# Two heads of attention scores: low parts over all 128 rows, and a different operand read with a stride

## The chip, the cores and the metric

The kernel runs on one core of one Trainium2 chip. The metric is the device time of the whole program in microseconds (us), the median of three runs.

## The reference

The input `x` (8 batches x 1024 nodes x 64 channels) passes four blocks, each of the form `x = x + block(relu(layernorm(x)), adj)`: a graph convolution with node-wise weights, a degree-normalised graph product, a graph attention network, and two graph products with dense weights. The change touches the third block only. Its core, for each of 8 heads and each of 8 batches (h is x after layernorm and relu):

```python
def gat_layer(x, graph, W, b):
    h = x @ W
    s = jnp.einsum('bnd,bmd->bnm', h, h) * graph
    s = jnp.where(s == 0.0, NEG_INF, s)
    a = jax.nn.softmax(s, axis=2)
    return jnp.einsum('bnm,bmd->bnd', a, h) + b
heads = jax.vmap(lambda W, b: gat_layer(flow_x, graph, W, b))(Wh, bh)
cat = jnp.moveaxis(heads, 0, 2).reshape(B, N, H * D)
x = jax.nn.leaky_relu(cat, negative_slope=0.01)
out = gat_layer(x, graph, W_out, b_out)
```

So there are 64 passes (8 batches x 8 heads), and each has a 1024 x 1024 score matrix that is masked, put through a softmax and multiplied by the values. A last attention layer (`gat_layer` with `W_out`) follows with one pass a batch.

## The kernel before, in words

Function `heads` does the 64 passes, from about 477 us to 2344 us of the span. A score matrix is `x M x^T` with a 64 x 64 matrix M per head. Its products are made in fp32r, and precision is kept by splitting both factors in a high and a low part. `batch_x` holds x and -x side by side, so that the transposed `xx` has x in rows 0 to 63 and -x in rows 64 to 127; ScalarE writes its high part `xx_h` (L1207), VectorE the low part `xx_l` (L1329). `make_u` (L1070, L1071) multiplies by M; ScalarE writes the high part `u_high2` (L1178), and VectorE writes `att.u` (L1298), which holds minus the high part in rows 0 to 63 and the low part minus the sign in rows 64 to 127, so that one 128-row product gives (high + low) times `xx_h`.

A pass works on 8 score tiles (j = 0 to 7) of 128 nodes x 1024 neighbours. For each tile TensorE does, in an order written out by hand in `head_pair`:

- `scores` of the tile three ahead: two 128x512 halves into the PSUM tile `s_ps`. Each half gets one sweep over all 128 rows with `xx_h` (L1118, two instructions). The products with `xx_l` contract 64 rows only: the left half uses rows 0 to 63 of `att.u` (L1119), the right half rows 64 to 127 of `u_high2` (L1121). The order is L1118, L1118, L1119, L1121;
- `att.turn`: eight 128x128 transposes of the finished exponents (L950);
- at every odd tile `att.mix_values`: eight sweeps of 512 columns by 64 output rows, the products of values and probabilities (L960), into `o_ps`;
- and once or twice a pass `head_out` (L1078, at j = 0 and 5), `make_u` (L1070 and L1071, at j = 2 and 3) and `project` (L1085, after j = 7).

VectorE multiplies the scores by the adjacency out of PSUM (L970), masks zeros (L975, L980), and twice a pass runs `normalise` (L1306), which multiplies the mixed sums `o_ps` by the inverse softmax sums `rinv_rows` into `o_norm`. ScalarE takes the exponents (L993), copies the transposes out of PSUM (L1003), adds biases (L1185, L1187), and once a pass `keep_part` (L1193) copies the projected half-pass out of PSUM. GpSimd adds and copies small things; SyncE spreads the inverse sums over the partitions through DRAM (L1093, L1096): in `rinv_rows` they lie in the order (n j), j = 0 to 3 fastest, while `o_ps` has the order (j n). `normalise` therefore reads `rinv_rows` with a stride of four elements.

The engines are coupled by semaphores. TensorE may write score tile g when VectorE has read tile g - 2 (`s_used`), may transpose a tile when its exponents are there (`exp_ok`), and `misc`, one PSUM bank, goes round between `turn_x`, `make_u`, `head_out` and `project` by `misc_ok` and `misc_used`. At each new batch `turn_x` (L1063) and the copies after it stand in the way of the next scores.

The output attention of the last layer uses a general `Attention.scores` (L932 on): per half one sweep over 128 rows with `xx_h` (L939) and one over 128 rows with `xx_l` (L940).

Of the kernel before, what the change touches and what calls it, by code (L numbers as in the profile page):

```python
# [7 lines left out]
ALU = mybir.AluOpType  # L8
ACT = mybir.ActivationFunctionType
AX = mybir.AxisListType  # L10

P = 128
# [31 lines left out]
def build_kernel(nc, x, adj, emb, l0_w, l0_b, l1_w, wh, bh, w_out, b_out, l3_w, out):  # L44
    B, N, C = x.shape
# [4 lines left out]
    HN = N // 2  # L50
# [3 lines left out]
    with ExitStack() as whole:  # L54
        def sb(name, shape, dt=F32, ctx=whole):
            return ctx.enter_context(nc.sbuf_tensor(name, shape, dt))
# [951 lines left out]
        def heads(proj):  # L1008
# [8 lines left out]
            with ExitStack() as ctx:  # L1017
                att = Attention(ctx, "h", 2)
                batch_x = sb("batch_x", [P, T, 2, C], ctx=ctx)
                u_high2 = sb("u_high2", [P, 2, N], F32R, ctx=ctx)  # L1020
# [5 lines left out]
                o_norm = sb("o_norm", [P, 2, HN], ctx=ctx)  # L1026
                rinv_rows = sb("rinv_rows", [P, 2, HN], ctx=ctx)
                rinv_line = nc.dram_tensor("rinv_line", (2, HN), F32, kind="Internal").ap()
                positive = sb("positive", [P, HN], ctx=ctx)
                part = sb("part", [P, HN], ctx=ctx)  # L1030
# [6 lines left out]
                misc, misc_ok, misc_used = att.misc, att.misc_ok, att.misc_used  # L1037
# [9 lines left out]
                def base(b, i, s):  # L1047
                    return 4 + PER_BATCH * b + 2 + 2 * USES * i + USES * s

                def xx_use(b):  # L1050
                    return 4 + PER_BATCH * b
# [5 lines left out]
                def turn_x(pe, use, count):  # L1057

                    pe.wait_ge(batch_ok, count)
                    for k in range(2):  # L1060
                        pe.wait_ge(misc_used, use + k + 1)
                        for m in range(4):
                            ins = nc.tensor.transpose(misc[:, m * P:(m + 1) * P],  # L1063
                                                      batch_x[:, 4 * k + m].rearrange("p k c -> p (k c)"), ident[:])
                        ins.then_inc(misc_ok, 1)

                def make_u(pe, use, k, xx, count):
                    pe.wait_ge(m_ok, count)
                    pe.wait_ge(misc_used, use + 1)
                    nc.tensor.matmul(misc[:], m_now[:], att.xx_h[:, xx, halves(k)], start=True, stop=False)  # L1070
                    nc.tensor.matmul(misc[:], m_now[:], att.xx_l[:, xx, halves(k)], start=False, stop=True)\  # L1071
                        .then_inc(misc_ok, 1)

                def head_out(pe, slot, p, at, half):
                    pe.wait_ge(w_ok, p + 1)
                    pe.wait_ge(att.av_used, 2 * p + half + 1)
                    pe.wait_ge(misc_used, at + CAT[half] + 1)
                    nc.tensor.matmul(misc[:], w_now[:, slot, 0:HID], o_norm[:, half], start=True, stop=True)\  # L1078
                        .then_inc(misc_ok, 1)
# [18 lines left out]
                @block.sync  # L1098
                def _(sp):
                    sp.wait_ge(att.start_ok, 5)  # L1100
                    sp.wait_ge(zeroed, 5)
                    with sp.Fori(0, PASSES // 2) as i:
                        for s in range(2):
                            p = 2 * i + s
                            spread(sp, 1 - s, 1, 2 * p + 1, 2 * p + 1, p + 1)
                            spread(sp, s, 0, 2 * p + 2, 2 * p + 1, p + 1)
                    p = PASSES
                    spread(sp, 1, 1, 2 * p + 1, 2 * p + 1, p + 1)
                    sp.wait_ge(rows_ok[0], 16 * p + 1)
                    sp.wait_ge(rows_ok[1], 16 * p + 16)  # L1110

                def scores(pe, slot, xx, j, g):

                    js, left, right = slice(j * P, (j + 1) * P), slice(0, HN), slice(HN, N)
                    s_ps = att.s_ps[j % 2]
                    pe.wait_ge(att.s_used, g + 1)
                    for hs in (left, right):
                        nc.tensor.matmul(s_ps[:, hs], att.u[:, slot, js], att.xx_h[:, xx, hs], start=True, stop=False)  # L1118
                    nc.tensor.matmul(s_ps[:, left], att.u[0:C, slot, js], att.xx_l[0:C, xx, left], start=False,  # L1119
                                     stop=True)  # L1120
                    nc.tensor.matmul(s_ps[:, right], u_high2[C:P, slot, js], att.xx_l[C:P, xx, right], start=False,  # L1121
                                     stop=True).then_inc(att.s_ok, 1)

                @block.tensor
                def _(pe):
                    turn_x(pe, 0, 1)
                    for k in range(2):
                        make_u(pe, 2 + k, k, 0, 1)
                    pe.wait_ge(misc_used, 5)
                    for j in range(3):  # L1130
                        scores(pe, 0, 0, j, j)
                    pe.wait_ge(att.start_ok, 5)
                    def head_pair(b, c, i, last):

                        for s in range(2):
                            p = H * b + 2 * i + s
                            at = base(b, i, s)
                            xx_next = 1 - c if s and last else c
                            for j in range(T):
                                g = T * p + j  # L1140
                                if j < 5:
                                    scores(pe, s, c, j + 3, g + 3)
                                else:
                                    scores(pe, 1 - s, xx_next, j - 5, g + 3)
                                att.turn(pe, j, g)
                                for quarter in (j % 4 - 1, j % 4) if j % 2 else ():
                                    if j < 4:
                                        att.mix_values(pe, 1 - s, 1, quarter, 2 * p, T * p - 1)
                                    else:
                                        if quarter == 0:  # L1150
                                            pe.wait_ge(values_ok, p + 1)
                                        att.mix_values(pe, s, 0, quarter, 2 * p + 1, T * p + 3)
                                if j in (0, 5):
                                    head_out(pe, 1 - s, p, at, j // 5)
                                elif j in (2, 3):
                                    make_u(pe, at + U[j - 2], j - 2, xx_next, p + 2)
                                if j == 7:
                                    project(pe, p, at, w_now[:, 1 - s, HID + 2:])

                    with pe.Fori(0, B // 2) as pair:  # L1160
                        for c in range(2):
                            b = 2 * pair + c
                            turn_x(pe, xx_use(b), b + 2)
                            with pe.Fori(0, H // 2 - 1) as i:
                                head_pair(b, c, i, False)
                            head_pair(b, c, H // 2 - 1, True)

                    p, at = PASSES, xx_use(B)
                    for quarter in range(4):
                        att.mix_values(pe, 1, 1, quarter, 2 * p, T * p - 1)  # L1170
                    for half in range(2):
                        head_out(pe, 1, p, at + half - CAT[half], half)
                    project(pe, p, at + 2 - PROJ, w_now[:, 1, HID + 2:])
# [16 lines left out]
                def keep_part(a, p, use):  # L1190
                    a.wait_ge(proj_ok, p + 1)
                    a.wait_ge(misc_ok, use + 1)
                    nc.scalar.activation(part[:], misc[:], ACT.Copy).then_inc(misc_used, 1)  # L1193

                @block.scalar
                def _(a):
# [30 lines left out]
                    for half in range(2):  # L1227
                        add_bias(a, 1, p, at + half, half)
                    keep_part(a, p, at + 2)


# [70 lines left out]
                def normalise(v, p, half):  # L1302

                    v.wait_ge(att.av_ok, 2 * p + half + 1)
                    v.wait_ge(rows_ok[half], 16 * p + (16 if half else 1))
                    nc.vector.tensor_tensor(o_norm[:, half].rearrange("p (j n) -> p j n", j=4),  # L1306
                                            att.o_ps[:].rearrange("p (j n) -> p j n", j=4),
                                            rinv_rows[:, half].rearrange("p (n j) -> p j n", j=4), ALU.mult)\
                        .then_inc(att.av_used, 1)

                @block.vector
# [314 lines left out]
```

## Time and profile before

| | us |
|---|---|
| median of three runs | 2786.02 |
| runs, lowest to highest | 2784.11 to 2786.12 |
| the profiled execution | 2789.05 |
| its span, first to last instruction | 2787.3 |

| engine | busy us | share of the span |
|---|---|---|
| TensorE, matmuls | 2537.6 | 91% |
| TensorE, weight loads | 1520.0 | 55% |
| VectorE | 2268.5 | 81% |
| ScalarE | 1906.1 | 68% |
| GpSimd | 489.8 | 18% |

These shares are means over stages with different limits; the changed code runs in two thirds of the span, so the rows further below are taken from inside that stage. A matmul's own duration includes the way through the array, which overlaps with the next one's; the cost of a matmul in a stream is the distance from its start to the next start.

### The profile page before, as it was taken

How to read it: one execution, taken by the hardware profiler on the slowest of the kernel's cores; microseconds unless marked ns; L12 is line 12 of the kernel's file. 1: busy time of each engine (PE TensorE's matmuls, PEld its weight loads, DVE VectorE, ACT ScalarE, POOL GpSimd, SP SyncE). 2: the span in 40 equal slices, each digit the busy share in tenths (PEclk: the TensorE clock that was granted, in tenths of full speed). 3: DMA queues.
4: the chain of work that ended last, by engine and by line, in shares of the span. 5: the costliest groups of instructions: out<-in, count | busy, mean ns of one | idle time of the engine just before them, and what ended most of it. 6: DMA issues, size and time to landing. Idle time of an engine off the chain costs nothing. (4 is left out here: it accounts for less than half of the span.)

```text
span 2787.3 us, 45402 instructions
## 1 busy us (share of the span) xinstructions
PE 2537.6 (91%) x13382; PEld 1520.0 (55%) x13382; DVE 2268.5 (81%) x3383; ACT 1906.1 (68%) x3548; POOL 489.8 (18%) x555
## 2 busy tenths in 40 slices
PE   5989864999999899999989999999999997999499
PEld 4779853455455455455545545545554553555278
DVE  4245555999899899899989989989998996999722
ACT  4346541778678688777868868777786875777443
POOL 1036611111111111111111111121111112000100
PEclk9989976999999999999999999999999998999799
DMA  4000000011010001000000101000010011000001
GB/s 109 0 16 0 0 0 31 16 23 19 16 19 19 17 19 23 16 20 19 19 16 19 23 16 19 19 16 19 19 23 16 19 19 42 1 0 0 0 0 30
DMA packets 63786, 50.07 MB, mean 18 GB/s; under 512 B 44376, under 2 KB 45920, under 8 KB 63456
## 3 DMA queue, kind: packets, MB, share of 16 engines
q1 hardware_dynamic: 63712, 48.98, 8.2%
q8 instruction: 59, 0.97, 0.2%
q14 instruction: 15, 0.12, 0.0%
HBM read 44.51 MB, written 4.46 MB: 18 GB/s over the span
## 5 line engine op out<-in xcount | busy, mean ns | idle before, releaser
L993 ACT ACTIVATE scoreh<-scoreh,lowh 128x1024 f32<-128x1024 f32 x513 | 589.9, 1150 | 213.2 <-DVE lowh L980 213.2
L970 DVE TENSOR_TENSOR scoreh<-s_psh,adjs 128x1024 f32<-128x1024 f32 x514 | 625.1, 1216 | 49.5 <-PE s_psh L1121 49.5
L980 DVE CUSTOM_DVE_ANT_0 scoreh<-scoreh,zeroh 128x1024 f32<-128x1024 f32 x513 | 640.8, 1249 | 0.0
L1003 ACT ACTIVATE prob_th<-turnedh 128x512 f32<-128x512 f32 x1024 | 550.8, 591 | 34.1 <-PE turnedh L950 34.1
L950 PE MATMUL turnedh<-ident,scoreh 128*128 128x128 f32 x4096 | 568.6, 283 | 0.0
L950 PEld LDWEIGHTS turnedh<-ident,scoreh 128*128 128x128 f32 x4096 | 446.3, 143 | 128.2 <-issue 97.0
L960 PE MATMUL o_psh<-prob_th,valuesh 128*64 128x512 f32 x2064 | 499.8, 605 | 0.2 <-DVE o_norm L1306 0.2
L1118 PE MATMUL s_psh<-xx_hh,uh 128*128 128x512 f32 x1030 | 409.5, 479 | 1.5 <-DVE uh L1298 1.5
L975 DVE TENSOR_SCALAR zeroh<-scoreh 128x1024 f32<-128x1024 f32 x514 | 353.8, 688 | 0.1
L1235 POOL TENSOR_TENSOR cat<-cat,positive 128x512 f32<-128x512 f32 x130 | 166.8, 1283 | 822.5 <-ACT positive L1187 822.5
L1118 PEld LDWEIGHTS s_psh<-xx_hh,uh 128*128 128x128 f32 x1030 | 178.5, 193 | 177.2 <-issue 159.8
L1121 PE MATMUL s_psh<-xx_lh,u_high 64*128 64x512 f32 x515 | 261.3, 507 | 0.0
L1119 PE MATMUL s_psh<-xx_lh,uh 64*128 64x512 f32 x515 | 259.9, 505 | 0.0
L960 PEld LDWEIGHTS o_psh<-prob_th,valuesh 128*64 128x64 f32 x2064 | 125.5, 136 | 192.2 <-issue 190.4
L1119 PEld LDWEIGHTS s_psh<-xx_lh,uh 64*128 64x128 f32 x515 | 95.9, 186 | 192.7 <-issue 192.7
L1078 PE MATMUL misch<-o_norm,w_now 128*128 128x512 f32 x260 | 148.6, 655 | 27.3 <-DVE o_norm L1306 27.3
L1306 DVE TENSOR_TENSOR o_norm<-o_psh,rinv_rows 128x512 f32<-128x512 f32 x130 | 142.5, 1096 | 6.9 <-DMA rinv_rows<-rinv_line 5.5
L1178 ACT ACTIVATE u_high<-misch 128x512 fp32r<-128x512 f32 x130 | 78.3, 603 | 88.6 <-PE misch L1071 88.6
L1284 POOL CAST m_now<-m_split 128x128 fp32r x64 | 36.2, 565 | 543.2 <-PE misch L1071 543.2
L386 PE MATMUL turned<-ident,rows 128*128 128x128 f32 x320 | 49.1, 309 | 82.3 <-ACT rows L425 82.3
L693 ACT ACTIVATE scaled<-prod,emb_t 128x128 f32<-128x128 f32 x256 | 73.1, 371 | 68.3 <-PE prod L774 59.2
L1185 ACT ACTIVATE cat<-misch,w_now 128x512 f32<-128x512 f32 x130 | 89.3, 687 | 32.0 <-PE misch L1078 32.0
(212 smaller groups left out, 3967.4 us busy)
## 6 DMA issues: line engine op xcount, KB each, us to landing
rinv_rows<-rinv_line SPq DMA_DIRECT2D x129, 256.0 KB, 4.0
adjs<-in_adj SPq DMA_DIRECT2D x8, 512.0 KB, 7.0
rinv_line<-rinvh SPq DMA_DIRECT2D x129, 2.0 KB, 1.4
res<-in_x SPq DMA_DIRECT2D x8, 256.0 KB, 4.9
res_kept<-res SPq DMA_DIRECT2D x1, 2048.0 KB, 6.4
res_again<-res_kept SPq DMA_DIRECT2D x1, 2048.0 KB, 7.6
out<-res_again SPq DMA_DIRECT2D x8, 256.0 KB, 2.6
w_heads<-in_L_gnn_Wh SPq DMA_DIRECT2D x2, 256.0 KB
```

The lines of the kernel that those rows point to most:

```text
L950: ins = nc.tensor.transpose(self.turned[k][:, m * P:(m + 1) * P], self.score[:, j % 4, c:c + P], ident[:])
L960: ins = nc.tensor.matmul(self.o_ps[(m % 2) * C:(m % 2 + 1) * C, :], self.values[:, slot, m, :], self.prob_t[:, half, m, :], start=(m < 2), ...
L970: nc.vector.tensor_tensor(self.score[:, j % 4, :], self.s_ps[j % 2][:], adjs[:, j, :], ALU.mult)\
L975: nc.vector.tensor_scalar(self.zero[:, j % 2, :], self.score[:, j % 4, :], 0.0, -NEG_INF, ALU.is_equal, ALU.mult).then_inc(self.zero_ok, 1)
L980: nc.vector.tensor_tensor_reduce(self.score[:, j % 4, :], self.score[:, j % 4, :], self.zero[:, j % 2, :], 1.0, 3.0e38, ALU.add, ALU.min, ...
L993: nc.scalar.activation(self.score[:, j % 4, :], self.score[:, j % 4, :], ACT.Exp, scale=-1.0, bias=self.low[:, slot, j:j + 1], accum_out=s ...
L1003: nc.scalar.activation(self.prob_t[:, j // 4, 4 * k:4 * k + 4, (j % 4) * P:(j % 4 + 1) * P], self.turned[k][:].rearrange("p (m n) -> p m n ...
L1078: nc.tensor.matmul(misc[:], w_now[:, slot, 0:HID], o_norm[:, half], start=True, stop=True)\
L1118: nc.tensor.matmul(s_ps[:, hs], att.u[:, slot, js], att.xx_h[:, xx, hs], start=True, stop=False)
L1119: nc.tensor.matmul(s_ps[:, left], att.u[0:C, slot, js], att.xx_l[0:C, xx, left], start=False, stop=True)
L1121: nc.tensor.matmul(s_ps[:, right], u_high2[C:P, slot, js], att.xx_l[C:P, xx, right], start=False, stop=True).then_inc(att.s_ok, 1)
L1235: nc.gpsimd.tensor_tensor(cat[:, halves(half)], cat[:, halves(half)], positive[:], ALU.add)\
```

## The change

Three edits. `heads` drops its own `scores` and calls `att.scores`, which contracts all 128 rows with `xx_l` too and goes half by half: four 128-row sweeps of 512 columns (`xx_h`, `xx_l`, `xx_h`, `xx_l`). `normalise` writes `o_norm` in the order (n j), reads `rinv_rows` contiguously, and reads `o_ps` in PSUM with a stride of 128 elements in the innermost loop of four. What follows (`head_out`, `cat`, `project`) works on that order unseen, and `keep_part` restores the old order: it reads `misc` in PSUM with a stride of four elements and writes `part` contiguously.

```diff
-                def scores(pe, slot, xx, j, g):
-                    js, left, right = slice(j * P, (j + 1) * P), slice(0, HN), slice(HN, N)
-                    s_ps = att.s_ps[j % 2]
-                    pe.wait_ge(att.s_used, g + 1)
-                    for hs in (left, right):
-                        nc.tensor.matmul(s_ps[:, hs], att.u[:, slot, js], att.xx_h[:, xx, hs], start=True, stop=False)
-                    nc.tensor.matmul(s_ps[:, left], att.u[0:C, slot, js], att.xx_l[0:C, xx, left], start=False,
-                                     stop=True)
-                    nc.tensor.matmul(s_ps[:, right], u_high2[C:P, slot, js], att.xx_l[C:P, xx, right], start=False,
-                                     stop=True).then_inc(att.s_ok, 1)
...
-                                    scores(pe, s, c, j + 3, g + 3)
+                                    att.scores(pe, s, c, j + 3, g + 3)
...
-                    nc.scalar.activation(part[:], misc[:], ACT.Copy).then_inc(misc_used, 1)
+                    nc.scalar.activation(part[:].rearrange("p (j n) -> p j n", j=4),
+                                         misc[:].rearrange("p (n j) -> p j n", j=4), ACT.Copy).then_inc(misc_used, 1)
...
-                    nc.vector.tensor_tensor(o_norm[:, half].rearrange("p (j n) -> p j n", j=4),
-                                            att.o_ps[:].rearrange("p (j n) -> p j n", j=4),
-                                            rinv_rows[:, half].rearrange("p (n j) -> p j n", j=4), ALU.mult)\
+                    nc.vector.tensor_tensor(o_norm[:, half].rearrange("p (n j) -> p n j", j=4),
+                                            att.o_ps[:].rearrange("p (j n) -> p n j", j=4),
+                                            rinv_rows[:, half].rearrange("p (n j) -> p n j", j=4), ALU.mult)\
                         .then_inc(att.av_used, 1)
```

The function that `heads` now calls was there before, for the output attention:

```python
def scores(self, pe, slot, xx, j, g):
    pe.wait_ge(self.s_used, g + 1)
    rows = self.u[:, slot, j * P:(j + 1) * P]
    for half in range(2):
        hs = slice(half * HN, (half + 1) * HN)
        nc.tensor.matmul(self.s_ps[j % 2][:, hs], rows, self.xx_h[:, xx, hs], start=True, stop=False)
        ins = nc.tensor.matmul(self.s_ps[j % 2][:, hs], rows, self.xx_l[:, xx, hs], start=False, stop=True)
    ins.then_inc(self.s_ok, 1)
```

## Rows read from the trace of the kernel before

**Rows 1.** Busy time of each engine in three successive passes: stretch, its length, engines.

```profile
core 0: us, PE busy (x) PEld busy (x) DVE busy (x) ACT busy (x) POOL busy (x), PEclk, DMA share, GB/s
1244.00:1271.35 27.35, 27.34 (x142) 14.25 (x140) 26.85 (x39) 21.99 (x41) 4.76 (x5) 1.00 0.09 19
...
1298.70:1326.05 27.35, 27.34 (x142) 14.25 (x140) 26.85 (x39) 21.99 (x41) 4.75 (x5) 1.00 0.11 19
```

**Rows 2.** Waits within one pass: total us, times, longest.

```profile
PEld s_psh L1119 <- issue: 2.9, 8, 0.4
...
DVE scoreh L970 <- PE s_psh L1121: 0.5, 1, 0.5
PEld turnedh L950 <- ACT prob_th L1003: 0.5, 2, 0.2
```

**Rows 3.** Timeline of TensorE, two score blocks and the second's end: start, duration.

```profile
1258.06 0.40 PE L1071 MATMUL misch<-xx_lh,m_now 128*128 128x512 f32 x1
1258.30 0.63 PE L1118 MATMUL s_psh<-xx_hh,uh 128*128 128x512 f32 x2
1258.86 0.49 PE L1119 MATMUL s_psh<-xx_lh,uh 64*128 64x512 f32 x1
...
1259.28 1.09 PE L950 MATMUL turnedh<-ident,scoreh 128*128 128x128 f32 x8
1260.13 0.71 PE L1118 MATMUL s_psh<-xx_hh,uh 128*128 128x512 f32 x2
1260.77 0.49 PE L1119 MATMUL s_psh<-xx_lh,uh 64*128 64x512 f32 x1
1260.78 0.49 PE L1121 MATMUL s_psh<-xx_lh,u_high 64*128 64x512 f32 x1
1261.20 1.09 PE L950 MATMUL turnedh<-ident,scoreh 128*128 128x128 f32 x8
```

**Rows 4.** Timeline of TensorE in the output attention, one score block of `Attention.scores`.

```profile
2492.69 0.47 PE L939 MATMUL s_pso<-xx_ho,uo 128*128 128x512 f32 x1
...
2493.00 0.39 PE L940 MATMUL s_pso<-xx_lo,uo 128*128 128x512 f32 x1
...
2493.23 0.40 PE L939 MATMUL s_pso<-xx_ho,uo 128*128 128x512 f32 x1
...
2493.46 0.40 PE L940 MATMUL s_pso<-xx_lo,uo 128*128 128x512 f32 x1
```

**Rows 5.** Timeline of TensorE in the last block: a 128-row sweep of 512, then transposes.

```profile
2727.25 0.39 PE L398 MATMUL total_ps<-y_low,cols_h 128*128 128x512 f32 x1
2727.47 0.39 PE L399 MATMUL total_ps<-y_high,cols_l 128*128 128x512 f32 x1
2727.70 1.03 PE L386 MATMUL turned<-ident,rows 128*128 128x128 f32 x8
```

**Rows 6.** Costliest groups: count, busy us, mean ns of one, idle before.

```profile
L1119 PE MATMUL s_psh<-xx_lh,uh 64*128 64x512 f32 x515 | 259.9, 505 | 0.0
...
L1306 DVE TENSOR_TENSOR o_norm<-o_psh,rinv_rows 128x512 f32<-128x512 f32 x130 | 142.5, 1096 | 6.9 <-DMA rinv_rows<-rinv_line 5.5
```

**Rows 7.** Lines 1329, 1193 and 1306: duration min/median/max; who waited for 1193 and 1306.

```profile
L1329 DVE TENSOR_TENSOR xx_lh<-misch,xx_hh x16: 691/692/693, 490.1 to 2106.4; 128x512 f32 x16
...
L1193 ACT ACTIVATE part<-misch x65: 597/598/600, 525.3 to 2343.8; 128x512 f32<-128x512 f32 x65
...
  PE misch L1063: 11.4, 7
...
  PE misch L1078: 27.3, 9
```

**Rows 8.** Busy time of each engine across one change of batch, columns as in rows 1.

```profile
716.00:755.00 39.00, 33.01 (x150) 17.47 (x148) 30.59 (x42) 23.47 (x43) 6.35 (x7) 0.87 0.06 14
```

**Rows 9.** Timeline of TensorE at one change of batch, with waits.

```profile
1180.27 0.66 PE L1063 MATMUL misch<-ident,batch_x 128*128 128x128 f32 x4 [0.69 <-ACT part L1193]
...
1189.77 1.22 PE L1078 MATMUL misch<-o_norm,w_now 128*128 128x512 f32 x1 [3.49 <-DVE o_norm L1306]
```

More of the change, by code:

```diff
@@ L1130, in _ @@
                     for j in range(3):
-                        scores(pe, 0, 0, j, j)
+                        att.scores(pe, 0, 0, j, j)
                     pe.wait_ge(att.start_ok, 5)
@@ L1141, in head_pair @@
                                 if j < 5:
-                                    scores(pe, s, c, j + 3, g + 3)
+                                    att.scores(pe, s, c, j + 3, g + 3)
                                 else:
-                                    scores(pe, 1 - s, xx_next, j - 5, g + 3)
+                                    att.scores(pe, 1 - s, xx_next, j - 5, g + 3)
                                 att.turn(pe, j, g)
```

## The prediction

> **What bounds the kernel now.** The page's shares (TensorE 91%, VectorE 81%) average over all stages, so I first cut the heads' stage into single passes with the view of busy time by stretch. A steady pass takes 27.35 us, again and again; TensorE is busy for 27.34 of it at a granted clock of 1.00, VectorE for 26.85, ScalarE for 21.99, GpSimd for 4.8 [rows 1]. There are 64 passes: the 64-row score sweep was issued 515 times, which is 3 at the start and 8 in each of 64 passes [rows 6].
>
> A busy TensorE proves little, since matmul durations overlap, so the second view is the list of waits within one pass. It has no wait of TensorE's matmuls on another engine; its weight loads wait twice for ScalarE, 0.5 us in all, beside what is put down to issue; VectorE waits once, 0.5 us, for scores [rows 2]. So TensorE sets the pace of a pass, and VectorE follows half a microsecond behind the limit. That second number matters: a VectorE that got more than 0.5 us of work more per pass would take over, and a TensorE that gets more than 0.5 us less will stand level with today's VectorE.
>
> The third view is the timeline of TensorE, read from start to start. A score block after transposes begins at 1260.13; its first 64-row sweep starts at 1260.77 and the next transposes at 1261.20: 0.64 + 0.43 = 1.07 us. A block after `make_u` runs 1258.30, 1258.86, 1259.28: 0.56 + 0.42 = 0.98 us [rows 3]. The two 64-row sweeps start 0.01 us apart, so they do run side by side. But two 128-row sweeps and then one slot for the pair would be three slots, and these blocks take longer than that.
>
> **Edit 1: four 128-row sweeps instead of two and a pair.** It removes two 64-row sweeps per tile and adds two 128-row ones, with two weight loads for two. The same function already runs in the output attention: sweeps start at 2492.69, 2493.00, 2493.23 and 2493.46, so 0.31 for the first after transposes and 0.23 for each of the next two [rows 4]. What is missing there is the distance from the last sweep to transposes, since another kind of product follows; the last block has it: 2727.47 to 2727.70, 0.23 [rows 5]. The new block after transposes is thus 0.31 + 3 x 0.23 = 1.00 us against 1.07, and after `make_u`, whose last sweep leads to the next at 0.24 [rows 3], it is 4 x 0.23 = 0.92 against 0.98. The blocks after `head_out`, `mix_values` and `project` share the same tail (the last three steps), so I give them the same gain. It is 0.06 to 0.07 a tile; I take 0.065. Why a pair costs more than two full sweeps: from the last L1118 to the pair and from the pair to the transposes the block spends, in the case after `make_u`, 0.98 - 0.23 = 0.75 us, where three sweeps need 0.69.
>
> The Trainium skill, page "TensorEngine Tiling (Array Packing)", section "Key Properties", states that a change of tiling mode drains TensorE. The 0.42 to 0.43 us from the pair to the transposes, against 0.23 from a full sweep to transposes, agrees with it [rows 3, 5]. The same page's section "Theoretical Speedup" gives up to 2x for a contraction of 64 rows or less, which speaks against this change; it is weighed as case D below.
>
> Per pass: 8 x 0.065 = 0.52 us, so TensorE needs 27.35 - 0.52 = 26.83 us. Over 64 passes that is 33.3 us, with the three starting tiles 33.5. The weight loads are covered by the 0.23 us sweeps, as they are in rows 4. Nothing is queued differently: the wait on `s_used` stays at the head of the block, and both halves are finished at the end of the block as before.
>
> **Edit 2: `normalise` reads PSUM with a stride, SBUF without.** It runs twice a pass at 1096 ns [rows 6]. The same engine with the same shapes, one operand in PSUM and both contiguous, takes 692 ns (line 1329) [rows 7]; so the present stride of four elements in SBUF costs 1096 - 692 = 404 ns. No row shows a strided read of PSUM. Lower bound: it is free, 692 ns, VectorE's pass 26.85 - 0.81 = 26.04 us. Upper bound: I allow it twice the step that the SBUF stride costs, 692 + 808 = 1500 ns, VectorE's pass 26.85 + 0.81 = 27.66 us. I take the lower end: the only stride cost that the trace shows belongs to the operand that becomes contiguous, and the row whose PSUM operand is nearest in kind is 692. On that choice the edit itself is worth nothing in a steady pass: VectorE isn't the bound, and TensorE's work hides it. If the cover is gone it costs: above 26.83 us VectorE is what is late next.
>
> **Edit 3: `keep_part` reads PSUM with a stride.** Now 598 ns, once a pass [rows 7]; by the same steps 598 to 1406 ns. ScalarE has 27.35 - 21.99 = 5.4 us free per pass, which covers either end. Only at a change of batch does TensorE wait for it directly [rows 9], 7 times [rows 7]: 0 to 5.7 us in all. I take 0.
>
> **The changes of batch.** Seven times, TensorE is busy for only 33.0 of 39 us at a lower mean clock (0.87) [rows 8], and waits 3.5 us for `o_norm` [rows 9]; 27.3 us in 9 waits over the kernel [rows 7]. `normalise` stands in that chain: 0.40 us less each would give back about 3 us. On the other side some 3 score blocks of each such pass lie within waits, and their gain (8 x 3 x 0.065, 1.6 us) is not seen. With edit 3 between 0 and +5.7, I set the sum of these at 0, plus or minus 4.
>
> **Sum.** Against the profiled execution: 2789.05 - 33.5 = 2755.5 us. The median of the runs lies 3.0 us under the profiled one, so the forecast is 2752.5 us.
>
> **The rivals.**
>
> Case A, the forecast: TensorE stays the bound at 26.83 us a pass, `normalise` gets shorter. 2746 to 2758.
>
> Case B: the strided PSUM read costs what the SBUF stride did, `normalise` stays at 1096 ns. VectorE then needs 26.85 and TensorE 26.83 us, and neither has room for the other's unevenness. VectorE's single wait of 0.5 us falls in the tiles after `project`; if half of it stays, a pass takes 27.1 us, if none, 26.85. The middle, 26.97, gives 64 x 0.38 = 24 us less than now, and `keep_part` at 0.4 us more in 7 changes of batch gives 3 back: 2765 us. For it: the trace's one stride read costs this much. Against it: that one is in SBUF. The Trainium skill speaks for this case: the page "PSUM — Partial Sum Buffer", section "Specifications (TRN2)", gives PSUM lines of 8 bytes and says that a non-contiguous access slows matmuls, and the page "SBUF — State Buffer" has the matching rule with 16-byte lines, with which the 404 ns agree; no run here yet shows the PSUM half for VectorE.
>
> Case C, the slower side: the strided PSUM read costs twice the step, 1500 ns. VectorE takes over in every pass; it decides from 1096 + 500 / 2 = 1346 ns on. At 27.66 us a pass: 64 x 0.31 = +20 us, with 3 us each from `o_norm` and `keep_part` at the changes of batch: 2812 us. Against it: no row shows a stride that costs more than 404 ns.
>
> Case D, slower too: the 0.43 us before the transposes belongs to the heads and not to the 64-row pair. Then the block is 0.31 + 0.23 + 0.23 + 0.43 = 1.20 against 1.07, 512 times 0.13: 2853 us. If the pair were just one slot of 0.23 us that becomes two, it would be 512 x 0.23 = +118 us, 2904 us. The Trainium skill's page "TensorEngine Tiling (Array Packing)" with its twofold speedup would have it so. Against both: the 0.43 is the same wherever ScalarE and VectorE stand at that moment [rows 3], and the measured blocks already hold the pair's true price.
>
> Case E: another coupling (misc, the spread of the inverse sums) eats the gain and less than 0.2% is left. About 0.2%, 5.6 us, is what a measurement of this kernel can tell from no change. Against it: the waits show no such wait near its limit.
>
> **How the numbers follow.** A 0.63, B 0.25, C 0.04, D 0.03, E 0.05. Faster by over 0.2%: A and B, 0.88. Within 0.2%: E, 0.05. Slower: C and D, 0.07. A and B hold 0.88, and their own spreads reach from 2746 (the changes of batch give 4 us and the step is 0.07 a tile) to 2768 (B with a pass near 27.03); both ends leave out C, D, E and a little of A and B.
>
> **What would show it right or wrong.** In the changed kernel a steady pass should take 26.8 to 26.9 us with TensorE busy throughout; a score block between transposes 1.00 us with sweeps 0.23 us apart and 0.23 us to the transposes; `normalise` near 0.69 us and VectorE idle for about 0.8 us a pass. `normalise` near 1.1 us with TensorE waiting for VectorE speaks for B, above 1.35 us for C. A distance of 0.4 us from the last sweep to the transposes speaks for D. The prediction is wrong if the pass is below 26.7 us, since no step above gives more, or if the block shrinks and the pass does not.

## The result

The changed kernel takes 2745.1 us (median of 4 runs, 2742.7 to 2745.5) against 2785.2 us before (4 runs): ratio 0.9854, 95% interval 0.9837 to 0.9872. The forecast was 2752.5 us with a range from 2746.0 us up: the direction was right and 33 of the 40 us were foreseen, but the time lies 0.9 us under the range. The profiled execution took 2745.49 us (before 2789.05), its span 2743.7 us.

**Busy time, changed kernel.** Two successive passes in the view of busy time by stretch, to be held against [rows 1]:

```profile
core 0: us, PE busy (x) PEld busy (x) DVE busy (x) ACT busy (x) POOL busy (x), PEclk, DMA share, GB/s
1225.30:1252.00 26.70, 26.58 (x140) 16.31 (x140) 26.28 (x39) 21.93 (x42) 5.03 (x5) 1.00 0.13 20
1252.00:1278.70 26.70, 26.59 (x140) 16.31 (x140) 26.26 (x39) 21.90 (x42) 4.99 (x5) 1.00 0.12 20
```

A steady pass, taken from one `project` (L1085) to the next, is 26.72 us; it was 27.35, and 26.83 was forecast. TensorE is no longer busy throughout. VectorE's busy time fell by 0.57 us where 0.81 was expected; the two `normalise` give 0.85 us, and the masking (L980) takes 1273 ns instead of 1249 in the mean, 8 times a pass.

**The score blocks.** Timeline of TensorE in the changed kernel, the counterpart of [rows 3]:

```profile
1239.31 0.39 PE L1071 MATMUL misch<-xx_lh,m_now 128*128 128x512 f32 x1
1239.54 0.40 PE L939 MATMUL s_psh<-xx_hh,uh 128*128 128x512 f32 x1
1239.77 0.40 PE L940 MATMUL s_psh<-xx_lh,uh 128*128 128x512 f32 x1
1240.01 0.39 PE L939 MATMUL s_psh<-xx_hh,uh 128*128 128x512 f32 x1
1240.23 0.39 PE L940 MATMUL s_psh<-xx_lh,uh 128*128 128x512 f32 x1
1240.46 1.04 PE L950 MATMUL turnedh<-ident,scoreh 128*128 128x128 f32 x8
1241.25 0.47 PE L939 MATMUL s_psh<-xx_hh,uh 128*128 128x512 f32 x1
1241.57 0.39 PE L940 MATMUL s_psh<-xx_lh,uh 128*128 128x512 f32 x1
1241.79 0.39 PE L939 MATMUL s_psh<-xx_hh,uh 128*128 128x512 f32 x1
1242.02 0.40 PE L940 MATMUL s_psh<-xx_lh,uh 128*128 128x512 f32 x1
```

After `make_u` the block takes 1239.54 to 1240.46, 0.92 us; after transposes the first step is 0.32 and the next two 0.22 and 0.23, as forecast. But look at the eight transposes: 1240.46 to 1241.25 is 0.79 us, and in [rows 3] the same eight took 1259.28 to 1260.13, 0.85 us. The forecast counted the block up to the first transpose and missed 0.06 us behind it.

**The strided reads.** The groups of L1295 (`normalise`, 1096 ns in [rows 6]) and L1181 (`keep_part`, 598 in [rows 7]), duration min/median/max:

```profile
L1295 DVE TENSOR_TENSOR o_norm<-o_psh,rinv_rows x130: 651/680/692, 495.2 to 2293.2; 128x512 f32<-128x512 f32 x130
...
L1181 ACT ACTIVATE part<-misch x65: 597/599/603, 523.9 to 2300.3; 128x512 f32<-128x512 f32 x65
```

At both strides tried, the read of PSUM costs nothing: 680 ns against the 692 ns of the contiguous subtraction, 599 against 598. That was case A's condition.

**A new wait.** The end of a pass in both kernels, first before, then changed (ScalarE, GpSimd and TensorE in the timeline):

```profile
1267.16 1.06 ACT L1003 ACTIVATE prob_th<-turnedh 128x512 f32<-128x512 f32 x2
...
1267.96 1.09 PE L950 MATMUL turnedh<-ident,scoreh 128*128 128x128 f32 x8
1268.12 0.69 ACT L1185 ACTIVATE cat<-misch,w_now 128x512 f32<-128x512 f32 x1
1268.68 0.70 ACT L1187 ACTIVATE positive<-misch,w_now 128x512 f32<-128x512 f32 x1
...
1268.98 1.94 PE L960 MATMUL o_psh<-prob_th,valuesh 128*64 128x512 f32 x8
...
1269.52 1.28 POOL L1235 TENSOR_TENSOR cat<-cat,positive 128x512 f32<-128x512 f32 x1 [10.24 <-ACT positive L1187]
...
1270.93 0.65 PE L1085 MATMUL misch<-cat,w_now 128*64 128x512 f32 x2
```

```profile
1247.09 1.15 ACT L993 ACTIVATE scoreh<-scoreh,lowh 128x1024 f32<-128x1024 f32 x1 [0.67 <-DVE lowh L980]
...
1248.24 1.06 ACT L1003 ACTIVATE prob_th<-turnedh 128x512 f32<-128x512 f32 x2
...
1248.87 0.90 PEld L950 LDWEIGHTS turnedh<-ident,scoreh 128*128 128x128 f32 x8 [0.36 <-ACT prob_th L1003]
...
1249.19 0.69 ACT L1173 ACTIVATE cat<-misch,w_now 128x512 f32<-128x512 f32 x1
1249.76 0.69 ACT L1175 ACTIVATE positive<-misch,w_now 128x512 f32<-128x512 f32 x1
...
1249.94 1.94 PE L960 MATMUL o_psh<-prob_th,valuesh 128*64 128x512 f32 x8
...
1250.60 1.29 POOL L1224 TENSOR_TENSOR cat<-cat,positive 128x512 f32<-128x512 f32 x1 [9.81 <-ACT positive L1175]
...
1252.02 1.08 PE L1085 MATMUL misch<-cat,w_now 128*64 128x512 f32 x4
```

In both, `project` starts 0.13 us after GpSimd's sum ends (1269.52 + 1.28 = 1270.80; 1250.60 + 1.29 = 1251.89), and 0.13 us is the median over the passes of both. So the kernel before already waited there. Its busy row hid this: the eight L960 sweeps are drawn 1.94 us long whatever follows, and so cover a `project` that starts up to 0.2 us late.

### The profile page after: what moved, and what is told of

Same layout as the page of the kernel before. It is cut to its first block and busy times, and to the rows that moved or that the text cites. A ratio compares the mean times of both kernels' runs of the same rounds, so it can differ in the third digit from the quotient of the medians.

```text
span 2743.7 us, 45402 instructions
## 1 busy us (share of the span) xinstructions
PE 2483.7 (91%) x13382; PEld 1652.7 (60%) x13382; DVE 2229.5 (81%) x3383; ACT 1903.9 (69%) x3548; POOL 506.7 (18%) x555
## 5 line engine op out<-in xcount | busy, mean ns | idle before, releaser
L980 DVE CUSTOM_DVE_ANT_0 scoreh<-scoreh,zeroh 128x1024 f32<-128x1024 f32 x513 | 653.0, 1273 | 0.0
L950 PE MATMUL turnedh<-ident,scoreh 128*128 128x128 f32 x4096 | 544.7, 277 | 0.0
L950 PEld LDWEIGHTS turnedh<-ident,scoreh 128*128 128x128 f32 x4096 | 480.4, 142 | 89.3 <-ACT prob_th L1003 22.8
L960 PE MATMUL o_psh<-prob_th,valuesh 128*64 128x512 f32 x2064 | 500.4, 606 | 0.0
L939 PE MATMUL s_psh<-xx_hh,uh 128*128 128x512 f32 x1030 | 491.9, 478 | 1.5 <-DVE uh L1287 1.5
L940 PE MATMUL s_psh<-xx_lh,uh 128*128 128x512 f32 x1030 | 412.8, 401 | 0.0
L975 DVE TENSOR_SCALAR zeroh<-scoreh 128x1024 f32<-128x1024 f32 x514 | 353.7, 688 | 0.1
L939 PEld LDWEIGHTS s_psh<-xx_hh,uh 128*128 128x128 f32 x1030 | 198.1, 192 | 161.4 <-issue 126.6
L960 PEld LDWEIGHTS o_psh<-prob_th,valuesh 128*64 128x64 f32 x2064 | 125.7, 136 | 192.6 <-issue 190.5
L940 PEld LDWEIGHTS s_psh<-xx_lh,uh 128*128 128x128 f32 x1030 | 198.8, 193 | 61.8 <-issue 32.8
L1078 PE MATMUL misch<-o_norm,w_now 128*128 128x512 f32 x260 | 147.1, 649 | 29.1 <-DVE o_norm L1295 27.6
L1273 POOL CAST m_now<-m_split 128x128 fp32r x64 | 53.4, 835 | 523.4 <-PE misch L1071 523.4
L993 ACT ACTIVATE scoreo<-scoreo,lowo 128x1024 f32<-128x1024 f32 x65 | 74.7, 1150 | 46.8 <-DVE lowo L980 45.7
L1173 ACT ACTIVATE cat<-misch,w_now 128x512 f32<-128x512 f32 x130 | 89.4, 688 | 23.1 <-PE misch L1078 18.4
L459 DVE TENSOR_TENSOR cols_l<-turned,cols_h 128x512 fp32r<-128x512 f32 x80 | 52.0, 686 | 61.7 <-ACT cols_h L433 61.4
```

Of the source, the lines that this page charges most:

```text
L939: nc.tensor.matmul(self.s_ps[j % 2][:, hs], rows, self.xx_h[:, xx, hs], start=True, stop=False)
L940: ins = nc.tensor.matmul(self.s_ps[j % 2][:, hs], rows, self.xx_l[:, xx, hs], start=False, stop=True)
L950: ins = nc.tensor.transpose(self.turned[k][:, m * P:(m + 1) * P], self.score[:, j % 4, c:c + P], ident[:])
L960: ins = nc.tensor.matmul(self.o_ps[(m % 2) * C:(m % 2 + 1) * C, :], self.values[:, slot, m, :], self.prob_t[:, half, m, :], start=(m < 2), ...
L975: nc.vector.tensor_scalar(self.zero[:, j % 2, :], self.score[:, j % 4, :], 0.0, -NEG_INF, ALU.is_equal, ALU.mult).then_inc(self.zero_ok, 1)
L980: nc.vector.tensor_tensor_reduce(self.score[:, j % 4, :], self.score[:, j % 4, :], self.zero[:, j % 2, :], 1.0, 3.0e38, ALU.add, ALU.min, ...
```

## The theories

A matmul's form is here how many rows and columns it uses, as the rows print it: 128*128, 64*128 or 128*64. Theory 1: the 64-row pair costs a price for entering and leaving its form, larger than the forecast's 0.065 us a tile. At first it also held that TensorE alone paced the kernel before and that VectorE's total would hold edit 1 alone; both fell with the experiments below.

Theory 2, formed then: a pass is paced by a loop. `project`, two more score blocks, products and transposes on TensorE; the third score block frees VectorE's one wait of the pass; from there VectorE works without a gap for some 13 us; ScalarE makes exponents, copies, `cat` and `positive`; GpSimd adds; `project` again. In this loop lie one `normalise` of the two, and three of the eight score blocks. Beside the loop stands TensorE's own total. The rival throughout: one engine's total (TensorE's or VectorE's) decides.

## The experiments

**Edit 1 alone.** The score change only; `normalise` and `keep_part` as before:

```diff
-                    nc.scalar.activation(part[:].rearrange("p (j n) -> p j n", j=4),
-                                         misc[:].rearrange("p (n j) -> p j n", j=4), ACT.Copy).then_inc(misc_used, 1)
+                    nc.scalar.activation(part[:], misc[:], ACT.Copy).then_inc(misc_used, 1)
```

and the same for `normalise`. 

> The changed kernel with edits 2 and 3 undone: four full sweeps, normalise and keep_part as before. Theory 1 (full sweeps freed more of TensorE than the forecast's 0.52 us a pass, and VectorE is now nearly as full as TensorE): VectorE was busy for 26.28 of 26.72 us in the changed kernel and gets two normalise of 0.43 us more each, so it needs 27.13 us; a pass takes 27.1 to 27.2 us and the time is 2770 to 2775 us. Rival (TensorE alone sets the pace, the shorter normalise is worth nothing, as the forecast had it for a steady pass): pass 26.7 to 26.85 us, time 2745 to 2755 us.

Measured: 2778.9 us (ratio to before 0.9970, interval 0.9958 to 0.9981), a pass 27.15 us. The pass is where theory 1 had it; the total is 4 us above its range, and the passes with a change of batch got longer, not shorter (277.2 us for the seven against 273.5 before). That TensorE alone sets the pace of the changed kernel falls: the longer `normalise` costs 0.43 us a pass.

**Edits 2 and 3 alone.** The reads only, with the kernel's own `scores` left in. 

> The kernel before with edits 2 and 3 alone: normalise and keep_part read PSUM with a stride, the scores keep the pair of 64-row sweeps. Theory 1: TensorE sets the pace at 27.35 us a pass, unchanged; only the changes of batch gain 0 to 4 us: 2781 to 2786 us, VectorE idle for 1.3 us a pass. Rival (the strided reads give most of the 40 us themselves): pass under 27.1 us, time under 2770 us.

Measured: 2767.7 us (0.9935, interval 0.9918 to 0.9951), a pass 27.12 us. Theory 1 in its first shape missed by far. The rival had the time (under 2770 us) and missed the pass by 0.02 us: the reads alone give 20 us, half of it all, and the pass stops at 27.12. The timeline of TensorE in this kernel shows where the 0.23 us went:

```profile
1257.83 1.94 PE L960 MATMUL o_psh<-prob_th,valuesh 128*64 128x512 f32 x8
1259.60 1.03 PE L1085 MATMUL misch<-cat,w_now 128*64 128x512 f32 x4
1260.56 0.73 PE L1118 MATMUL s_psh<-xx_hh,uh 128*128 128x512 f32 x2
```

From the products to `project` it is 1.77 us, where the kernel before has 1268.98 to 1270.93, 1.95 us; from `project` to the scores it is 0.96 where the pass before that had 1.01 (1243.59 to 1244.60). No other step of TensorE moved by more than 0.003 us in the median, and `project` now starts 0.35 us behind GpSimd's sum instead of 0.13. So 27.12 us is TensorE's own total with the pair, and the 27.35 us of before held 0.23 us of waiting for `cat`.

**The pair ahead of the full sweeps**, on top of edits 2 and 3:

```diff
-                    for hs in (left, right):
-                        nc.tensor.matmul(s_ps[:, hs], att.u[:, slot, js], att.xx_h[:, xx, hs], start=True, stop=False)
-                    nc.tensor.matmul(s_ps[:, left], att.u[0:C, slot, js], att.xx_l[0:C, xx, left], start=False,
-                                     stop=True)
-                    nc.tensor.matmul(s_ps[:, right], u_high2[C:P, slot, js], att.xx_l[C:P, xx, right], start=False,
-                                     stop=True).then_inc(att.s_ok, 1)
+                    nc.tensor.matmul(s_ps[:, left], att.u[0:C, slot, js], att.xx_l[0:C, xx, left], start=True,
+                                     stop=False)
+                    nc.tensor.matmul(s_ps[:, right], u_high2[C:P, slot, js], att.xx_l[C:P, xx, right], start=True,
+                                     stop=False)
+                    for hs in (left, right):
+                        ins = nc.tensor.matmul(s_ps[:, hs], att.u[:, slot, js], att.xx_h[:, xx, hs], start=False,
+                                               stop=True)
+                    ins.then_inc(att.s_ok, 1)
```

> Edits 2 and 3 with the pair of 64-row sweeps put ahead of the two 128-row sweeps in each score tile. Theory 1 (what costs is leaving the 64-row form, whoever comes next): 0.42 us from the pair to the next full sweep, 0.23 from the last full sweep to the transposes, transposes 0.11 us apart from the first one on, and one entry of about 0.1 us; a pass within 0.4 us of 27.35. Rival (the cost arises only where the pair meets fp32 transposes): 0.23 to 0.33 us from the pair to the next sweep, block under 0.95 us, pass near 26.4 to 26.7 us.

Measured: one run, 2765.8 us, a pass 27.10 us (27.12 with the pair behind). Timeline of TensorE:

```profile
1274.74 0.50 PE L1070 MATMUL misch<-xx_hh,m_now 128*128 128x512 f32 x1
1275.08 0.40 PE L1071 MATMUL misch<-xx_lh,m_now 128*128 128x512 f32 x1
1275.40 0.50 PE L1117 MATMUL s_psh<-xx_lh,uh 64*128 64x512 f32 x1
1275.41 0.50 PE L1119 MATMUL s_psh<-xx_lh,u_high 64*128 64x512 f32 x1
1275.84 0.73 PE L1122 MATMUL s_psh<-xx_hh,uh 128*128 128x512 f32 x2
1276.40 1.04 PE L950 MATMUL turnedh<-ident,scoreh 128*128 128x128 f32 x8
1277.37 0.50 PE L1117 MATMUL s_psh<-xx_lh,uh 64*128 64x512 f32 x1
```

The price moves with the pair. Entering costs 0.32 - 0.23 = 0.09 us (1275.08 to 1275.40); leaving takes 0.43 us from the pair to whatever follows, here a full sweep; and the two full sweeps behind it take 0.56 us, not 0.46, so what stands first behind the pair is late as well, by 0.10 us (with the pair behind it was the transposes, by 0.06). The transposes now give 0.97 us up to the pair. The rival, a price that only transposes cause, falls. The 0.10 us was not expected; it lies between the two full sweeps, which start 0.34 us apart (median) instead of 0.23.

The Trainium skill, "TensorEngine Tiling (Array Packing)", section "Key Properties", says that changing the tiling mode drains the engine; this trace agrees on both sides of the pair, and shows that one slot saved (0.23 us) is less than one entry and one exit (0.09 + 0.20 + 0.06). That this order is no slower over the whole pass has its reason in the tiles after `project` and after the products: those leave a form of 64 columns anyway, and there the entry costs nothing more.

**The two 64-row sweeps in turn**, on top of edits 2 and 3. The right half takes rows 0 to 63 as well:

```diff
-                    nc.tensor.matmul(s_ps[:, right], u_high2[C:P, slot, js], att.xx_l[C:P, xx, right], start=False,
+                    nc.tensor.matmul(s_ps[:, right], att.u[0:C, slot, js], att.xx_l[0:C, xx, right], start=False,
```

> Edits 2 and 3 with both 64-row sweeps on rows 0 to 63, so that they can't run side by side (the right half takes other factors than before). Theory 1 (the pair does run side by side and its price is the entry and exit): one more slot of 0.22 us per tile, block 1.29 us between transposes, pass 29.1 us, time about 2895 us. Rival (the pair doesn't run side by side in full and 0.42 us hides a second slot): block and pass hardly change, 1.07 to 1.12 and 27.35 to 27.8 us.

Measured: one run, 2895.5 us, a pass 28.95 us. Timeline of TensorE:

```profile
1204.11 0.63 PE L1118 MATMUL s_psh<-xx_hh,uh 128*128 128x512 f32 x2
1204.67 0.49 PE L1119 MATMUL s_psh<-xx_lh,uh 64*128 64x512 f32 x1
1205.01 0.39 PE L1121 MATMUL s_psh<-xx_lh,uh 64*128 64x512 f32 x1
1205.33 1.09 PE L950 MATMUL turnedh<-ident,scoreh 128*128 128x128 f32 x8
```

Against 27.12 that is 1.83 / 8 = 0.23 us a tile, one slot: running the pair side by side saves one whole slot. The pass is 0.15 us below the expectation, which had started from 27.35. The lines also say more of the price: the two sweeps start 0.34 us apart and the transposes follow 0.32 us later, each some 0.10 us more than a slot. So the 0.20 us behind the pair is better read as two parts of 0.10 us, one behind the first sweep in a new form and one ahead of the next form. The 0.10 us between the two full sweeps of the run before fits the first part. This reading is worked out from the distances and was not tried by itself.

**The scaled sum one tile earlier in the changed kernel.** `scaled_sum` is the first activation of `add_bias`, L1173:

```diff
+                                    if j == 6:
+                                        scaled_sum(a, 1 - s, p, at + CAT[1], 1)
                                     if j in (1, 7):
-                                        add_bias(a, 1 - s, p, at + CAT[j // 7], j // 7)
+                                        add_bias(a, 1 - s, p, at + CAT[j // 7], j // 7, early=j == 7)
```

> The changed kernel with one ScalarE copy of the second half moved: the scaled sum (cat) of head_out's second product is made one tile earlier, ahead of the exponents, where ScalarE waits 0.67 us for VectorE; only the relu part stays. Theory 2 (a pass is paced by a loop: project on TensorE, two score blocks and products, scores, 13 us of VectorE, then exponents, copies, cat and relu on ScalarE, the sum on GpSimd, project again): the loop loses 0.57 us on ScalarE, until project is held by the products ahead of it, which come 0.30 us earlier; pass 26.72 to about 26.42 us, 64 x 0.30 = 19 us off, time 2724 to 2730 us. Rival (VectorE or TensorE alone sets the pace and project's wait is only slack): pass stays at 26.72 us, 2743 to 2747 us.

Measured: 2729.5 us (ratio to the kernel before 0.9793, interval 0.9777 to 0.9810), a pass 26.52 us; 0.20 us less, not the 0.30 expected. Timeline of this kernel:

```profile
1236.93 0.69 ACT L1173 ACTIVATE cat<-misch,w_now 128x512 f32<-128x512 f32 x1
...
1237.71 1.15 ACT L993 ACTIVATE scoreh<-scoreh,lowh 128x1024 f32<-128x1024 f32 x1
...
1239.82 0.69 ACT L1180 ACTIVATE positive<-misch,w_now 128x512 f32<-128x512 f32 x1
...
1240.57 1.94 PE L960 MATMUL o_psh<-prob_th,valuesh 128*64 128x512 f32 x8
...
1240.65 1.66 POOL L1231 TENSOR_TENSOR cat<-cat,positive 128x512 f32<-128x512 f32 x1 [9.23 <-ACT positive L1180]
```

`cat` fills the 0.67 us in which ScalarE waited, at no cost to the exponents. The missing 0.10 us is GpSimd's: its sum now takes 1.66 us instead of 1.29, and `project` at 1242.43 still follows it by 0.12 us, 1.86 us behind the products instead of 1.77. This is the fastest of the runs here that leave nothing out.

**The same move in the kernel before.** 

> The kernel before with the same move alone (nothing of the change in it). Theory 2: the kernel before was not paced by TensorE alone but by the same loop at 27.35 us, with TensorE's own work at 27.12 us; the pass falls to 27.12 us and the time by 64 x 0.23 = 15 us, to 2769 to 2773 us. Rival (TensorE alone paced it, as the prediction had it): 27.35 us and 2783 to 2788 us, unchanged.

Measured: 2774.3 us (0.9956, interval 0.9939 to 0.9972), a pass 27.15 us; L960 at 1263.37, L1085 at 1265.14, 1.77 us. The time is 1.3 us above its range and the pass 0.03 us above TensorE's 27.12. One ScalarE instruction, moved on an engine that was idle for a fifth of the pass, gives 12 us. That the kernel before was paced by TensorE alone is refuted.

**`normalise` in its old form for one half only.** Shown for the second half; the other experiment has `half == 0`:

```diff
+                    if half == 1:
+                        ins = nc.vector.tensor_tensor(o_norm[:, half].rearrange("p (j n) -> p j n", j=4),
+                                                      att.o_ps[:].rearrange("p (j n) -> p j n", j=4),
+                                                      rinv_rows[:, half].rearrange("p (n j) -> p j n", j=4), ALU.mult)
+                    else:
...
```

> The changed kernel with normalise in its old form for the second half only (the columns of that half then come in another order than keep_part expects). Theory 2: this normalise lies in VectorE's stretch between the scores after project and the next project, so its 0.43 us is in the loop in full: pass 26.72 + 0.43 = 27.15 us. Rival (VectorE's total decides, so each normalise counts alike): 26.9 to 27.0 us.

Measured: a pass 27.15 us (one run, 2771.5 us).

> The changed kernel with normalise in its old form for the first half only (the columns of that half then come in another order than keep_part expects). Theory 2: this normalise lies ahead of VectorE's one wait of 0.41 us for scores, outside the loop, and is hidden: pass 26.72 to 26.75 us. Rival (VectorE's total decides, so each normalise counts alike): 26.9 to 27.0 us.

Measured: a pass 26.72 us (one run, 2750.8 us). Both as the loop has it, to 0.01 us: the same 0.43 us costs 0.43 in one place and nothing in the other. One engine's total, TensorE's or VectorE's, would have counted both alike. The 5 us more in total lie in the passes with a change of batch (272.8 us for seven against 268.1); why is not shown.

**High parts only.** The changed kernel with two sweeps a tile instead of four; `scores_high` holds the two with `xx_h` only:

```diff
-                                    att.scores(pe, s, c, j + 3, g + 3)
+                                    scores_high(pe, s, c, j + 3, g + 3)
```

> The changed kernel without its two sweeps of xx_l (the scores then lack that low part): TensorE has 8 x 0.46 = 3.7 us less work a pass. Theory 2 (behind TensorE and the loop stands VectorE's own total, some 26.0 to 26.3 us): the pass falls by 0.4 to 0.7 us only, to 26.0 to 26.3 us, VectorE without a wait, and most of the 3.7 us appears as waits of TensorE. Rival (TensorE still paces the changed kernel alone): pass near 23 us, time near 2510 us.

Measured: one run, 2701.6 us, a pass 26.05 us:

```profile
1216.00:1242.00 26.00, 23.48 (x126) 13.12 (x124) 26.00 (x39) 21.76 (x41) 5.03 (x5) 1.00 0.11 20
```

VectorE is busy for all of it. Taking 3.7 us of work from TensorE gives 0.67 us: behind the loop stands VectorE's total, 26.05 us.

**Edit 1 with the scaled sum earlier.** 

> Edit 1 alone (four full sweeps, normalise in its old form) with the scaled sum moved one tile earlier as well. Theory 2: edit 1 alone ran at 27.15 us in the loop; the move gives 0.2 us as it did in the changed kernel, unless VectorE's total of about 26.0 + 0.85 = 26.85 us holds it: pass 26.85 to 26.95 us. Rival (in this kernel VectorE is already full at 27.15): pass 27.1 to 27.15 us.

Measured: one run, 2763.0 us, a pass 26.96 us, 0.19 less than edit 1 alone and 0.01 above the range. VectorE was not full at 27.15; the loop held it there too. So where theory 1 had met the 27.15 us of edit 1 alone, it had done so by VectorE's total, and that was luck.

## Why the prediction missed

The time lies just outside the range, but the nearness is partly luck. The forecast gave edit 1 0.52 us a pass and edit 2 nothing; in the loop they gave 0.20 and 0.42. Two errors of opposite sign left 0.52 against 0.63.

The passes in one table (each the median of the 56 steady distances from `project` to `project`):

| kernel | pass, us | what holds it |
|---|---|---|
| before | 27.35 | the loop |
| before, scaled sum earlier | 27.15 | TensorE's total, nearly |
| edits 2 and 3 | 27.12 | TensorE's total |
| edit 1 | 27.15 | the loop |
| all edits | 26.72 | the loop |
| all edits, `normalise` old in half 1 / half 0 | 27.15 / 26.72 | the loop |
| all edits, scaled sum earlier | 26.52 | the loop, by GpSimd |
| all edits, high parts only | 26.05 | VectorE's total |

**"So TensorE sets the pace of a pass": failed.** It stood on a busy time of 27.34 of 27.35 us and on a list with no wait of TensorE's matmuls [rows 1, 2]. Both are blind here: the products ahead of a late `project` are drawn long, and the wait of its weights appears as issue. TensorE's own total was 27.12. What would have shown it are the start distances: 1.95 us from the last products to `project` (1268.98 to 1270.93), which stays in the products' own form, where `make_u`, which changes the form as well, starts after only 1.87 us (1274.74 - 1272.87 in the run with the pair ahead, and the same in the kernel before).

**Edit 1, 0.065 us a tile: mis-sized.** The block itself went as worked out, 0.92 and 1.00 us. The term missed the 0.06 us behind the first transpose. TensorE is relieved of 8 x (0.06 + 0.06) = 0.96 us a pass, and needs about 27.12 - 0.96 = 26.2 us (an estimate), not 26.83. That the pass then was 26.72 and not 26.2 is the loop.

**Edit 2, "worth nothing in a steady pass": failed,** and was the larger miss. The price of the instruction was right (692 forecast, 680 median). But one of the two `normalise` lies in the loop and gives its full 0.43 us there.

The sum of the loop closes. These lines mark its first part, `project` and the end of VectorE's wait, first in the kernel before, then in the changed one:

```profile
1243.59 1.08 PE L1085 MATMUL misch<-cat,w_now 128*64 128x512 f32 x4
...
1252.57 1.23 DVE L970 TENSOR_TENSOR scoreh<-s_psh,adjs 128x1024 f32<-128x1024 f32 x1 [0.50 <-PE s_psh L1121]
```

```profile
1225.30 1.08 PE L1085 MATMUL misch<-cat,w_now 128*64 128x512 f32 x4
...
1234.08 1.23 DVE L970 TENSOR_TENSOR scoreh<-s_psh,adjs 128x1024 f32<-128x1024 f32 x1 [0.41 <-PE s_psh L940]
```

In the changed kernel VectorE's wait for scores ends at 1234.08, 8.78 us after `project` at 1225.30; before it ended at 1252.57, 8.98 us after 1243.59: edit 1 gives 0.20. (VectorE goes on when the third block's last sweep ends, so what the third pair costs behind itself doesn't count here.) From there to the next `project` it is 17.94 us against 18.36: edit 2 gives 0.42. Together 0.62 of the 0.63 measured. Alone the edits give 0.20 and 0.23 us, since edit 2 without edit 1 runs into TensorE's 27.12. The 0.20 us a pass that appear only with both are 13 us, about the 11 us by which 9 and 20 us fall short of 40.

**Edit 3: right. The changes of batch: the size within its bounds, the reason not shown.** `keep_part` costs 1 ns. The seven intervals from `project` to `project` that hold a change of batch went from 273.5 to 268.1 us; 7 x 0.63 = 4.4 us of that is the pass, and 1.0 us is left of what the prediction set at 0 plus or minus 4. But the gain that it named, shorter waits for `o_norm`, did not come: `head_out` waited 27.6 us in 8 waits, against 27.3 in 9 before. (Its other term, 8 x 3 x 0.065, counts eight changes where there are seven.) The mean granted clock in these intervals, a mix of the levels 1.2 and 2.4 GHz, was 0.83 to 0.87 before and 0.87 to 0.91 in the changed kernel, one profile of each; and the seven took 277.2 us with edit 1 alone and 267.1 us with edits 2 and 3 alone. What moves them stays open.

**Cases.** A was the nearest: unit price of the reads right, bound named wrongly. B and C needed a dear PSUM stride, which no run shows. The Trainium skill's rule of 8-byte PSUM lines ("PSUM — Partial Sum Buffer", section "Specifications (TRN2)") speaks of matmuls; the 680 and 599 ns here show that it doesn't carry over to reads by VectorE and ScalarE. D fell by the 0.23 us from the last sweep to the transposes. The prediction's own test, a pass below 26.7 us, was missed by 0.02 us, while 7 us of the total were off: the low end of the range, 0.07 us a tile, allowed nothing for an edit 2 that counts.

## What to carry to other kernels

A stream without a visible wait is not proof of a bound: compare each step's distance from start to start with the same step where nothing follows late, and give a suspected engine a bit more time in one place and in another; work that counts in one place and not in the other shows a loop. When two engines and a loop stand within 1 to 2% of each other, edits don't add up: count what each gives in every one of them, and take the largest. Halving the rows of a sweep lost time here, because the form was entered and left for every pair: count the entry and the exit against the slot saved.

## What the runs showed of the hardware

- Strided fp32 reads from PSUM cost nothing at both strides tried: 512 elements read in runs of four with a step of 128 elements, 680 ns on VectorE (692 for a contiguous subtraction of the same size); with a step of four, 599 ns on ScalarE (598 contiguous). The same step of four on an SBUF operand made the VectorE instruction 1096 ns.
- Between full sweeps, a pair of 64-row sweeps costs one slot (0.23 us), 0.09 us more ahead of it, 0.20 us more behind it, and 0.06 us (transposes) to 0.10 us (full sweeps) in what follows next.
- GpSimd's sum of 512 elements took 1.65 to 1.67 us wherever it began with 0.50 to 0.54 us of VectorE's zero test (L975) still to run: 192 times, in the three runs with the scaled sum moved. Wherever at most 0.16 us of the test was left, 479 times over the runs, it took under 1.30 us. That the two hinder each other is read from this; no run varies it by itself.
